# Layer norms moved from ScalarE to VectorE, regrouped one-hot matmuls and new issue orders in a transformer layer with a mixture of experts

### What is the reference?

```python
x = layernorm(x + attention(x))      # 16 heads of 8, plus 32 shared rotary dimensions, causal softmax
x = layernorm(x + ffn(x))
# attention: c_kv = x @ W_kv_down; k_rope = rotary(c_kv @ W_k_rope); q_rope = rotary(x @ W_q_rope)
#   scores = (q.k per head + q_rope.k_rope shared by the heads) / sqrt(8 + 32); softmax; @ v; @ W_o
# ffn: probs = softmax(x @ Wg) over 8 experts, the top two kept and normalised to gates cw
#   h = gelu(x @ Wu[e]); y_e = h @ Wd[e]; ffn(x) = gelu(x @ W1) @ W2 + sum over e of cw[e] * y_e
# layernorm(x) = (x - mean) / sqrt(var + 1e-5), no scale and no shift
```

### Which lines change?

Before, GpSimd computed variance plus epsilon, its power of -1/2, and for each tile of 128 tokens a shift of minus mean times that; ScalarE then applied the norm as scale times x plus shift. Now VectorE adds epsilon, GpSimd computes only the power, and VectorE applies the norm as (x - mean) * rstd in one instruction for each tile. In batch 0's score groups the stack matmuls of all heads of a bank come first, with the start flag on the first alone, and then all one-hot matmuls. All five orders are new; among other moves, all scores of batch 1 now come ahead of batch 3's fourth and later maxima groups, batch 3's rotary rows are spread by VectorE and batch 1's as well, and the loads of the expert weights are issued in another order.

```diff
 def score_group(n, g, bank):
...
                 for a, h in enumerate(range(first, first + heads)):
-                    to = bank[:, a * width:(a + 1) * width]
-                    mm = pe.matmul(to, k[:, h, kt * P:(kt + 1) * P], q[:, h, kt * P:T],
-                                   start=True, stop=n not in MAX_DIRECT)
-                    if n in MAX_DIRECT:
-                        mm = pe.matmul(to, selector[0:LO_ROWS + in_piece, h % in_piece, :], max_rows[0:LO_ROWS + in_piece, at, kt * P:T], start=False, stop=True)
+                    mm = pe.matmul(bank[:, a * width:(a + 1) * width], k[:, h, kt * P:(kt + 1) * P], q[:, h, kt * P:T],
+                                   start=a == 0 or n not in MAX_DIRECT, stop=n not in MAX_DIRECT)
+                if n in MAX_DIRECT:
+                    for a, h in enumerate(range(first, first + heads)):
+                        mm = pe.matmul(bank[:, a * width:(a + 1) * width],
+                                       selector[0:LO_ROWS + in_piece, h % in_piece, :],
+                                       max_rows[0:LO_ROWS + in_piece, at, kt * P:T], start=False, stop=a == heads - 1)
...
-            def norm2(n, j):                       # ScalarE
-                tiles = range(j * NT // LAST_PARTS[n], (j + 1) * NT // LAST_PARTS[n])
-                act.wait_ge(pool_shift2, n * NT + tiles.stop)
-                for t in tiles:
-                    act.activation(tokens[:, n, t, :], tokens[:, n, t, :], ACT.Identity, bias=shift[1][:, n, t:t + 1],
-                                   scale=rstd[1][:, n, t:t + 1]).then_inc(act_norm2, 1)
...
             def deviation2(n, j):                  # GpSimd
-                pool.tensor_scalar(var_eps[1][:, n, tiles], mean_var[1][:, n, tiles, 1], EPS, None, ALU.add
-                                   ).then_inc(pool_rstd2, 1)
-                pool.wait_ge(pool_rstd2, done + 1)
+                tiles = tiles_of(n, j)
+                pool.wait_ge(dve_ln2, ln2_before(n, j) + 2 * (tiles.stop - tiles.start) + 1)
                 pool.tensor_tensor(rstd[1][:, n, tiles], var_eps[1][:, n, tiles], minus_half[:, tiles], ALU.pow
                                    ).then_inc(pool_rstd2, 1)
-                pool.wait_ge(pool_rstd2, done + 2)
-                for t in range(tiles.start, tiles.stop):
-                    pool.tensor_scalar(shift[1][:, n, t:t + 1], mean_var[1][:, n, t, 0:1], rstd[1][:, n, t:t + 1], -1.0,
-                                       ALU.mult, ALU.mult).then_inc(pool_shift2, 1)
...
             def variance2(n, j):                   # VectorE
-                for i, t in enumerate(token_tiles(n, j)):
-                    dve.wait_ge(dve_ln2, n * N_LN2 + j * N_LN2 // LAST_PARTS[n] + 1 + i)
+                tiles = tiles_of(n, j)
+                count = tiles.stop - tiles.start
+                for i, t in enumerate(range(tiles.start, tiles.stop)):
+                    dve.wait_ge(dve_ln2, ln2_before(n, j) + 1 + i)
                     dve.bn_aggr(mean_var[1][:, n, t, :], stats[1][:, n, t, :]).then_inc(dve_ln2, 1)
+                dve.wait_ge(dve_ln2, ln2_before(n, j) + 2 * count)
+                dve.tensor_scalar(var_eps[1][:, n, tiles], mean_var[1][:, n, tiles, 1], EPS, None, ALU.add
+                                  ).then_inc(dve_ln2, 1)
+
+            def norm2(n, j):                       # VectorE
+                tiles = tiles_of(n, j)
+                dve.wait_ge(pool_rstd2, sum(LAST_PARTS[:n]) + j + 1)
+                for t in range(tiles.start, tiles.stop):
+                    dve.tensor_scalar(tokens[:, n, t, :], tokens[:, n, t, :], mean_var[1][:, n, t, 0:1],
+                                      rstd[1][:, n, t:t + 1], ALU.subtract, ALU.mult).then_inc(dve_norm2, 1)
```

The first norm (`norm1`, `deviation1`, `variance1`) is changed in the same way. The end of VectorE's order becomes:

```diff
-    add_expert:3:7 add_expert:3:8 moments2:3:0 variance2:3:0 moments2:3:1 variance2:3:1
+    add_expert:3:5 add_expert:3:6 add_expert:3:7 add_expert:3:8 moments2:3:0 variance2:3:0 moments2:3:1
+    variance2:3:1 norm2:3:0 norm2:3:1
```

More of the change, by code:

```diff
@@ L118 @@
[L118 to L127, removed]
@@ L128 @@
-    down:3:2@1 down:3:3@0 down:3:4@5 down:3:5@2 down:3:6@3 down:3:7@6 down:3:8@4
+    down_project:2:0@4 project_qk:1:0@3 keep_warm:0:1 project_rope:1:0@0 project_qk:2:0@6 project_v:1:0@2
+    project_v:2:0@5 project_rope:2:0@1 down_project:3:0@4 max_group:0:0@0 max_group:0:1@3 max_group:0:2@6
+    max_group:0:3@1 project_qk:3:0@4 max_group:0:4@0 max_group:0:5@3 max_group:0:6@6 project_rope:3:0@1
+    max_group:0:7@0 transpose_max:0:0@3 max_group:0:8@5 max_group:0:9@6 max_group:0:10@2 max_group:0:11@0
@@ new lines @@
+    score_group:0:0@3 project_v:3:0@5 score_group:0:1@6 score_group:0:2@2 score_group:0:3@0 score_group:0:4@3
+    transpose_max:0:1@6 score_group:0:5@4 max_group:1:0@2 values_step:0:0 values_step:0:1 values_step:0:2
+    max_group:1:1@0 max_group:1:2@3 max_group:1:3@2 max_group:1:4@4 values_step:0:3 score_group:0:6@6
+    score_group:0:7@0 max_group:1:5@3 max_group:1:6@2 max_group:1:7@4 max_group:1:8@6 max_group:1:9@1
+    max_group:1:10@0 max_group:1:11@3 max_group:2:0@2 max_group:2:1@4 values_step:0:4 max_group:2:2@6
@@ new lines @@
+    score_group:0:8@1 score_group:0:9@0 transpose_max:1:0@3 score_group:0:10@2 score_group:0:11@4
+    max_group:2:3@1 max_group:2:4@6 max_group:2:5@3 max_group:2:6@0 max_group:2:7@2 max_group:2:8@4
+    max_group:2:9@1 max_group:2:10@6 values_step:0:5 values_step:0:6 values_step:0:7 score_group:1:0@3
+    score_group:1:1@0 max_group:2:11@2 max_group:3:0@4 max_group:3:1@5 score_group:1:2@1 score_group:1:3@3
+    score_group:1:4@0 score_group:1:5@6 transpose_av:0:0@2 transpose_max:2:0@1 max_group:3:2@4 score_group:1:6@3
@@ new lines @@
+    values_step:1:0 score_group:1:7@5 score_group:1:8@0 score_group:1:9@6 score_group:1:10@2 score_group:1:11@3
+    max_group:3:3@4 max_group:3:4@5 max_group:3:5@1 max_group:3:6@0 values_step:1:1 max_group:3:7@6
+    max_group:3:8@4 max_group:3:9@5 max_group:3:10@2 max_group:3:11@1 transpose_attn:0:0@3 values_step:1:2
+    values_step:1:3 values_step:1:4 score_group:2:0@0 values_step:1:5 values_step:1:6 transpose_max:3:0@6
+    values_step:1:7 project_out:0:0@4 score_group:2:1@5 score_group:2:2@2 score_group:2:3@1 transpose_av:1:0@0
@@ new lines @@
+    score_group:2:4@3 score_group:2:5@6 score_group:2:6@4 values_step:2:0 score_group:2:7@5 transpose_attn:1:0@2
+    score_group:2:8@1 values_step:2:1 values_step:2:2 score_group:2:9@0 score_group:2:10@3 score_group:2:11@6
+    transpose_x1:0:0@4 values_step:2:3 project_out:1:0@5 values_step:2:4 values_step:2:5 router:0:0@1
+    score_group:3:0@2 score_group:3:1@0 score_group:3:2@3 values_step:2:6 values_step:2:7 score_group:3:3@4
+    score_group:3:4@5 score_group:3:5@6 score_group:3:6@2 score_group:3:7@1 score_group:3:8@0 score_group:3:9@3
@@ new lines @@
+    values_step:3:0 transpose_av:2:0@4 values_step:3:1 score_group:3:10@5 score_group:3:11@6 transpose_x1:1:0@2
+    values_step:3:2 transpose_attn:2:0@4 values_step:3:3 up:0:0@1 up:0:1@0 up:0:2@3 up:0:3@5 project_out:2:0@6
+    values_step:3:4 values_step:3:5 values_step:3:6 values_step:3:7 up:0:4@4 up:0:5@6 down:0:0@1 down:0:1@0
+    transpose_x1:2:0@3 down:0:2@5 down:0:3@4 down:0:4@1 transpose_av:3:0@0 up:0:6@6 up:0:7@5 up:0:8@4 up:1:0@2
+    up:1:1@3 up:1:2@0 router:1:0@1 transpose_attn:3:0@6 router:2:0@5 up:1:3@4 up:1:4@2 down:0:5@1 up:1:5@3
@@ new lines @@
+    down:0:6@5 project_out:3:0@6 up:1:6@0 down:0:7@1 down:0:8@4 down:1:0@2 down:1:1@6 up:1:7@3 up:1:8@5 up:2:0@0
+    up:2:1@1 down:1:2@4 up:2:2@2 down:1:3@3 down:1:4@6 up:2:3@5 up:2:4@0 down:1:5@4 down:1:6@1 down:1:7@2
+    down:1:8@3 down:2:0@6 down:2:1@5 down:2:2@4 down:2:3@0 down:2:4@1 transpose_x1:3:0@2 up:2:5@3 up:2:6@6
+    up:2:7@5 up:2:8@4 router:3:0@0 up:3:0@2 up:3:1@1 up:3:2@3 down:2:5@6 down:2:6@5 up:3:3@0 up:3:4@4 up:3:5@2
+    up:3:6@6 down:2:7@1 down:2:8@3 up:3:7@5 down:3:0@0 down:3:1@4 down:3:2@1 up:3:8@2 down:3:3@3 down:3:4@6
@@ L129 @@
+    down:3:5@0 down:3:6@5 down:3:7@4 down:3:8@1
 """
@@ L146 @@
[L146 to L149, removed]
+    copy_ckv:1:0 round_rope:0:0 copy_ckv:2:0 stack_heads:0:4 copy_hi_qk:1:0 spread_rope:0:0 copy_hi_qk:2:0
@@ new lines @@
+    stack_heads:1:0 load_wide:0:1 copy_ckv:3:0 spread_rope:0:2 stack_heads:2:2 stack_heads:2:3 stack_heads:1:1
+    place_values:2:0 copy_hi_qk:3:0 place_values:1:0 copy_max:0:0 round_rope:1:0 stack_heads:3:4 exp_group:0:0
+    exp_group:0:1 exp_group:0:2 exp_group:0:3 exp_group:0:4 round_rope:2:0 exp_group:0:5 copy_max:0:1
+    stack_heads:2:4 spread_rope:2:0 stack_heads:3:3 exp_group:0:6 exp_group:0:7 wide_scale:0:0 wide_scale:0:1
+    round_rope:3:0 wide_hi:0:0 wide_hi:0:1 wide_hi:0:2 copy_max:1:0 exp_group:0:8 exp_group:0:9 exp_group:0:10
@@ new lines @@
+    exp_group:0:11 wide_scale:0:3 wide_scale:0:4 wide_hi:0:3 wide_hi:0:4 place_values:3:0 exp_group:1:0
+    exp_group:1:1 copy_av:0:0 exp_group:1:2 exp_group:1:3 exp_group:1:4 exp_group:1:5 copy_max:2:0 exp_group:1:6
```

(111 more changed lines are left out.)

86 lines of the change are left out of this document (5 added, 81 removed).

### What does the profiler show before the change?

One profiled execution on the slowest core, in us unless ns is written; L12 is line 12 of the kernel. 1 busy time (PEld: TensorE's weight loads), 2 busy tenths in 40 slices (PEclk: granted clock), 3 DMA queues, 4 the chain that ended last, 5 costly groups with the idle time before them and its releaser, 6 DMA issues.

```text
span 134.9 us, 4012 instructions; the slowest of 8 cores (132.0 to 134.9 us)
## 1 busy us (share of the span) xinstructions
PE 119.2 (88%) x1512; PEld 94.0 (70%) x1512; DVE 100.5 (75%) x276; ACT 104.7 (78%) x209; POOL 90.9 (67%) x161
## 2 busy tenths in 40 slices
PE   6877779869998979999999999999999999999800
PEld 4445564438566846666767789999999999999800
DVE  0589999999797997962333728988999985398850
ACT  3475779974981967899999999979939999994121
POOL 7969640053759995897798947955966379966442
PEclk9999999986999999999999999999999999999995
DMA  4713679899799350000000000000000100100011
GB/s 124 175 52 86 181 203 197 206 177 223 150 196 196 103 149 7 5 0 10 0 0 5 0 7 0 5 2 0 5 0 0 44 0 0 44 0 5 0 41 39
DMA packets 5940, 8.89 MB, mean 66 GB/s; under 512 B 642, under 2 KB 4450, under 8 KB 5922
## 3 DMA queue, kind: packets, MB, share of 16 engines
q1 hardware_dynamic: 5418, 7.99, 25.4%
q10 hardware_dynamic: 504, 0.66, 1.7%
HBM read 4.13 MB, written 0.52 MB: 35 GB/s over the span
## 4 chain that ended last, share of the span: by engine, by line
PE 59%; DVE 18%; DMA 13%; issue 3%; ACT 3%; POOL 1%; SPq 1%; POOLq 0%; DVEq 0%
PE banks L621 35%; DMA stacks<-stacks 10%; PE banks L723 8%; PE avbank L744 8%; DVE neg_max L1069 4%; DMA xT_in<-x_turned 3%; DVE xT_in L1161 3%; DVE rope_products L1063 2%; DVE rope_rows L443 2%; DVE qk L1033 2%; DVE stacks L504 1%; PE banks L690 1%; PE banks L726 1%; PE banks L753 1%; DVE rope_rows L445 1%
## 5 line engine op out<-in xcount | busy, mean ns | idle before, releaser
L1069 DVE TENSOR_REDUCE neg_max<-banks 128x2 f32<-128x512 f32 (+1 forms) x48 | 29.7, 680 | 1.7 <-PE banks L690 1.6
L879 ACT ACTIVATE probs<-banks 128x512 f32<-128x512 f32 x48 | 26.2, 660 | 5.3 <-PE banks L723 2.5
L450 POOL TENSOR_TENSOR hid_lo<-wide_in,hid_hi 128x512 f16<-128x512 f32 x19 | 22.4, 1196 | 8.5 <-ACT wide_in L926 8.5
L979 POOL TENSOR_SCALAR_AFFINE_SELECT probs<-probs 128x256 f32<-128x256 f32 (+1 forms) x48 | 22.1, 482 | 6.5 <-ACT probs L879 5.7
L925 ACT ACTIVATE hid_hi<-banks 128x512 f16<-128x512 f32 x36 | 24.2, 673 | 2.4 <-PE banks L621 2.3
L621 PE MATMUL banks<-wide_hi,hid_hi 128*128 128x128 f16 x144 | 25.0, 219 | 0.0
L621 PE MATMUL banks<-wide_lo,hid_hi 128*128 128x128 f16 x144 | 25.0, 219 | 0.0
L621 PE MATMUL banks<-wide_hi,hid_lo 128*128 128x128 f16 x144 | 25.0, 219 | 0.0
L926 ACT ACTIVATE wide_in<-banks 128x512 f32<-128x512 f32 x36 | 24.6, 683 | 0.0
L1161 DVE SCALAR_TENSOR_TENSOR xT_in<-banks,gates,xT_in 128x128 f32<-128x128 f32 x64 | 19.5, 344 | 3.4 <-PE banks L621 1.3
L621 PE MATMUL banks<-x1T_lo,wide_hi 128*128 128x256 f16 x72 | 19.6, 273 | 0.0
(11 more groups left out here) (142 smaller groups left out, 268.9 us busy)
## 6 DMA issues: line engine op xcount, KB each, us to landing
stacks<-stacks SPq DMA_DIRECT2D x2, 1152.0 KB, 13.3
stacks<-qk SPq DMA_DIRECT2D x21, 64.0 KB
wide_in<-w_up SPq DMA_DIRECT2D x3, 384.0 KB, 5.1
wide_in<-w_down SPq DMA_DIRECT2D x2, 384.0 KB, 10.7
xT_in<-x_turned SPq DMA_DIRECT2D x4, 128.0 KB, 4.5
xT_in<-x SPq DMA_DIRECT2D x1, 512.0 KB, 6.1
wide_in<-w_down ACTq DMA_DIRECT2D x1, 384.0 KB, 6.8
out<-xT_in SPq DMA_DIRECT2D x3, 128.0 KB, 1.7
```

The lines of the kernel that those rows point to most:

```text
L450: engine.tensor_tensor(hid[LO][:, e, :], hid_full[:, e, :], hid[HI][:, e, :], ALU.subtract).then_inc(semaphores["split_hidden"], 1)
L879: act.activation(probs[:, g, :], bank_of["score_group", n, g], ACT.Exp, scale=SCORE_SCALE).then_inc(act_exp, 1)
L979: pool.affine_select(out=block_of, in_=block_of, compare_op=ALU.is_ge, fill=0.0, base=0, pattern=[[0, heads], [1, P]], channel_multiplier= ...
L1069: dve.tensor_reduce(maxima(n)[:, t, piece, first:first + nh], bank_of["max_group", n, g].rearrange("p (h k) -> p h k", h=nh), AX_X, ALU.ma ...
```

### How long did it take before?

| | before |
|---|---|
| time, median of 3 runs | 135.96 us (135.91 to 140.1) |
| time of the profiled execution | 136.8 us |
| span of the profiled execution, slowest core | 134.9 us (cores: 132.0 to 134.9) |
| TensorE busy | 119.2 us (88%) |
| VectorE busy | 100.5 us (75%) |
| ScalarE busy | 104.7 us (78%) |
| GpSimd busy | 90.9 us (67%) |
| mean granted TensorE clock, slowest core | 0.977 |

### What happened to the run time?

Run time went up by 5.6%.

| | before | after |
|---|---|---|
| time, median | 135.94 us | 143.89 us |
| ratio of the times, 95% interval | | 1.056 (1.051 to 1.062) |
| time of the profiled execution | 136.8 us | 142.93 us |
| its span, slowest core | 134.9 us | 141.1 us |
| last matmul starts at | 127.52 us | 133.89 us |

The account below looks back on a forecast made before the run. TensorE, gapless from 51 us to its last matmul, was taken as a floor, so time could be won only ahead and behind: 135.96 - 1.3 (tail) - 1.0 (front) = 133.7 us, between 131.3 and 136.0.

Parts of the forecast that it names:

- The stretch in which TensorE has no gap: From 51 us to its last matmul TensorE is always busy with the same matmuls, so this part cannot shrink: no change.
- The price of a norm instruction on VectorE: VectorE applying the last tile's norm was estimated at 0.25 us, half of ScalarE's time.
- The tail: Behind the last matmul: two shifts, one epsilon step, hand-overs and part of the norm go away, saving 1.3 us.
- The front: Ahead of 51 us, TensorE is fed irregularly; batch 1's scores fill its waits for maxima, saving 1 us.
- The regrouped one-hot matmuls: Batch 0's score groups: one-hot matmuls as many and as long as before, so 0.
- The way to the other side: VectorE's added work makes TensorE wait 5 us for maxima or hidden splits: 138.7 us; slower by over 2% given 0.08.

### Why was the prediction wrong?

I forecast 133.7 us, faster by 2%; measured were 143.9 us, slower by 5.6%. The main cause of the outcome is the move of the norms to VectorE. With the norm steps cut down to one column and waiting for nothing, the changed kernel took 1.001 times the kernel before (0.997 to 1.006) instead of 1.056; the same cut in the kernel before took it to 0.991. So the move carries 4.6 of the 5.6%, about 6.3 us, and the rest of the change 1.0%. With the old orders kept and only the norms moved, the kernel took 141.7 us, ratio 1.038.

**The stretch in which TensorE has no gap: no change.** This step failed. I read "busy for 25 of 25 us" as a floor: the stretch could not shrink, and the sum let it grow by 0 without looking at how little slack stood behind it. In that stage VectorE takes up every down product and nearly half of the hidden splits (17 of 36 before, 15 after), and TensorE needs both. After the change TensorE stood still for 2.2 us between 80 and 100 us and for 1.5 us between 100 and 120, on every core: 1.7 us waiting for a norm, 1.1 for hidden splits and 0.8 for the low part of the transposed tokens, all made by VectorE. VectorE was busy for 19.2 of the 20 us after 100. That is 3.7 us where I had written 0. On the slowest core 1.7 us of lost rate come on top (granted 0.50 from 87 to 90 us and 0.80 to 91), but the slowest core of the kernel before lost as much between 25 and 40 us (granted 0.89), so the clock adds nothing to the difference.

**The price of a norm instruction on VectorE, 0.25 us.** Undisturbed it takes 0.34 us. Beside GpSimd's work it took up to 1.19 us, and the sixteen took 10.5 us where I had named 4: 5.4 us of their own and 5.1 us of being stopped. The steps are nine, not eight. The pattern repeats, because GpSimd finishes the power, and this event lets VectorE start the norm and GpSimd start its next hidden split, which comes 0.06 us ahead in the case shown by the timeline (82.58 against 82.64 us). Each of the two norm instructions then lasted 1.1 to 1.2 us, as long as one split of GpSimd (1.15 us). A GpSimd that waits, after each power but the last batch's, until VectorE has applied the norm made all sixteen short (334 to 349 ns) and the kernel 3.3 us faster, 140.5 us. The Trainium skill, "SBUF — State Buffer", section "Who interferes with whom", states that VectorE and GpSimd share a pair of SBUF ports, that a VectorE `tensor_scalar` that uses both pairs contends with GpSimd, and that whoever comes second is fully blocked until the other's instruction ends. The trace agrees on the blocking: 1.19 us beside a split of 1.15 us, 0.34 us alone; it does not show the ports. The same section of the Trainium skill says that a VectorE instruction with two SBUF inputs contends with a GpSimd instruction that reads SBUF. The trace agrees here as well: VectorE's own hidden split, started at 84.85 us while GpSimd's splits ran until 85.96, took 1.66 us, and 0.67 us at its shortest elsewhere.

**The wait in order.** I did not count that VectorE runs one fixed order. A norm step that waits for a power on another engine stops all sums and splits behind it: 3.0 us in all by the groups of the norm lines. With GpSimd held, 3.2% (about 4.4 us) of loss are left; the norms' 5.4 us of work, the waits for the power, GpSimd's holding and the rest of the change are in it together, and no run splits them further.

**The tail, 1.3 us saved.** The part that I summed was right in size: from the last statistics to the last norm 2.3 us instead of 3.7, 1.4 us less. What the sum left out is that VectorE comes to the end with a backlog. A norm step of batch 2, at 131.4 us, took 1.4 us for its two instructions beside a GpSimd split, then twelve sums in one row; the last sum ended 2.8 us after the last matmul instead of 1.5. So 1.3 us were given back, and 0.1 us is what the tail gained.

**The front, 1 us saved by the new orders.** This step failed too, and by more than the slowest cores show. There the first hidden product started 0.8 us later and the last maximum 1.2 us later (60.1 instead of 58.9 us), although the clock dip near 30 us was gone (granted 1.00 instead of 0.89 between 25 and 40 us). On cores at full clock in both kernels the first hidden product started 3.2 us later (75.6 instead of 72.4 us): TensorE had no gap from 40 to 80 us before and 2.6 us of gaps after, the longest a wait of 2.1 us for a maximum of VectorE, while VectorE was busy for 14.8 of the 15 us from 25 to 40 us (13.8 before; slowest cores). With the norms nearly free in both, 2.6 us of the later start remain, so they belong to the orders and score steps; no run says which of the moves costs them. With the norms nearly free the new orders also end sooner behind the last matmul (5.2 instead of 6.6 us), so that the rest of the change costs about 1.4 us in all (137.0 against 135.6 us) rather than saving 1.

**The regrouped one-hot matmuls, 0.** No run isolates them. In the trace matmuls of 256 columns follow each other by 0.11 us in both arrangements at full clock, which fits the 0.

**The way to the other side** that I named, a VectorE with more work that makes TensorE wait 5 us for its maxima or hidden splits, priced at 138.7 us, was near the mechanism. It had the engine right. It did not have the longest wait in the stage of the experts, 1.7 us for the norm itself, nor the stopping by GpSimd, and it started from savings that did not come. I gave slower only 0.08 and had no number for VectorE's room in each stage. Its mean share of 75% averages a stage with idle time (before the change 12.8 of 24 us busy between 51 and 75 us) and one nearly full (17.9 of 20 between 80 and 100 us), and seven of the nine norm steps fall after 80 us.

**What stays open.** With the new orders and the norms put back on ScalarE the kernel took 147.1 us, more than as changed. ScalarE there waits in its own order for GpSimd's shifts, at places that I chose; whether better places would bring it near 137 us was not tried. So the runs show that the norms on VectorE carry most of the loss, in the new orders and in the old, not that ScalarE would carry them better in the new orders.

### What carries over to other kernels?

Before moving a step to an engine with spare time, read that engine's busy time in the stage where the step will run, and what waits for the engine there; a mean over the span hides a full stage. A step that another engine releases stops everything behind it in a fixed order, so its price is its work plus the wait. Where one event releases a VectorE instruction and frees GpSimd for a long one, look at the start times of both: here a wait that kept GpSimd back for a moment made the kernel 3.3 us faster. Before calling a stage level between two traces, compare cores with the same granted clock: here the slowest cores showed 0.8 us where cores at full clock showed 3.2.

### What did the hardware show that was not expected?

- A VectorE `tensor_scalar` on 128x128 float32 in SBUF takes 0.34 us alone and 1.19 us beside GpSimd's `tensor_tensor` of 1.15 us; a two-column `tensor_scalar` took 0.85 us instead of 0.17 us.
- After pauses of TensorE in the stage of the experts (1.7 and 0.5 us, between 83 and 87 us), the slowest core ran at the lower clock: granted 0.50 from 87 to 90 us, 1.7 us of rate in all on top of the gaps. The pauses alone did not bring it about: all eight cores had them, and six kept a granted clock of 1.00 from 80 to 100 us. Three of these six had a dip between 40 and 60 us instead, and three had none before their last matmul.
